# A new fixed order for the pieces of work of all engines in a six-layer attention kernel

## The edit

The five lists are reordered and shifted. The pieces themselves, their instructions, waits and buffers stay; the loop over `n` runs over one more step at each end, because the shifts are larger, and pieces of steps outside the stack are left out as before. Shown are the loop, TensorE's list in full, and the parts of the lists of ScalarE and VectorE around the end of a step. In the new lists `n` and `u` stand one step (four units) further on, so `u - 4` in the new TensorE list is `u` in the old one. The lists of GpSimd and SyncE are reordered in the same manner.

```diff
@@ emit()
-    for n in range(steps.start - 2, steps.stop + 3):
+    for n in range(steps.start - 3, steps.stop + 4):
@@ TensorE: body()
+    unit(scores, u - 6)
+    step(gates, n - 3)
+    step(ups, n - 3)
+    unit(mask_scores, u - 5)
+    step(down, n - 3)
+    unit(spread_keys, u - 5)
+    unit(project_heads, u - 8)
+    unit(mask_scores, u - 4)
+    unit(keys, u - 4)
+    unit(queries, u - 4)
+    unit(heads, u - 7)
+    unit(lengths, u - 4)
+    unit(keys, u - 3)
+    unit(scores, u - 5)
+    unit(some_values, u - 4, 0)
+    unit(queries, u - 3)
+    unit(spread_keys, u - 4)
+    unit(project_heads, u - 7)
+    unit(heads, u - 6)
+    unit(lengths, u - 3)
+    unit(keys, u - 2)
+    unit(scores, u - 4)
+    unit(project_heads, u - 6)
+    unit(queries, u - 2)
+    unit(spread_keys, u - 3)
+    unit(some_values, u - 4, 1)
+    unit(heads, u - 5)
+    unit(lengths, u - 2)
+    unit(some_values, u - 3, 0)
+    unit(project_heads, u - 5)
+    unit(mask_scores, u - 3)
+    unit(scores, u - 3)
+    step(centre, n - 2)
+    unit(spread_keys, u - 2)
+    unit(some_values, u - 3, 1)
+    step(variance, n - 2)
+    unit(keys, u - 1)
+    unit(queries, u - 1)
+    unit(heads, u - 4)
+    step(spread_rstd, n - 2)
+    unit(lengths, u - 1)
     unit(mask_scores, u - 2)
-    step(spread_rstd, n - 2)
-    unit(scores, u - 2)
-    step(gates, n - 2)
-    step(ups, n - 2)
-    step(down, n - 2)
-    unit(mask_scores, u - 1)
-    unit(spread_keys, u - 1)
-    unit(keys, u)
-    unit(queries, u)
-    unit(some_values, u, 0)
-    unit(heads, u - 3)
-    unit(lengths, u)
-    unit(keys, u + 1)
-    unit(scores, u - 1)
-    unit(some_values, u, 1)
-    unit(spread_keys, u)
-    unit(queries, u + 1)
-    unit(some_values, u + 1, 0)
-    unit(mask_scores, u + 1)
-    unit(heads, u - 2)
-    unit(lengths, u + 1)
-    unit(project_heads, u - 4)
-    unit(mask_scores, u)
-    unit(project_heads, u - 3)
-    unit(scores, u)
-    unit(queries, u + 2)
-    unit(spread_keys, u + 1)
-    unit(keys, u + 2)
-    unit(heads, u - 1)
-    unit(project_heads, u - 2)
-    unit(lengths, u + 2)
-    unit(some_values, u + 1, 1)
-    unit(project_heads, u - 1)
-    unit(scores, u + 1)
-    unit(queries, u + 3)
-    step(centre, n - 1)
-    unit(spread_keys, u + 2)
-    step(variance, n - 1)
-    unit(keys, u + 3)
-    unit(heads, u)
-    unit(lengths, u + 3)
@@ ScalarE: body(), the part about the next step's input
...
+    unit(place_past, u - 4)
+    step(guess_deviations, n - 2)
+    unit(square_keys, u - 1)
+    unit(exponentials, u - 3)
+    unit(square_queries, u - 1)
+    unit(place_keys, u - 2)
+    unit(save_values, u - 4)
+    unit(some_values, u - 3, 1)
+    unit(split_weights, u - 1)
+    step(affine, n - 2)
+    unit(guess_lengths, u - 1)
+    step(gates, n - 2)
+    unit(place_own, u - 3)
+    step(next_input, n)
...
-    step(keep_centred, n - 1)
-    step(square_centred, n - 1)
-    unit(split_weights, u + 3)
-    step(guess_deviations, n - 1)
-    unit(some_values, u + 1, 1)
-    unit(square_keys, u + 3)
-    unit(square_queries, u + 3)
-    unit(exponentials, u + 1)
-    unit(save_values, u)
-    unit(place_keys, u + 2)
-    unit(guess_lengths, u + 3)
-    step(affine, n - 1)
-    step(gates, n - 1)
-    unit(place_own, u + 1)
-    step(next_input, n + 1)
...
@@ VectorE: body(), the parts about the end of a step
...
+    step(hide, n - 2)
+    unit(subtract_max, u - 2)
+    step(finish, n - 2)
+    unit(queries_by_token, u - 1)
+    unit(place_own, u - 3)
     unit(normalise_keys, u - 1)
+    step(low_input, n)
...
-    step(hide, n - 1)
-    unit(root_lengths, u + 3)
-    step(finish, n - 1)
-    step(low_input, n + 1)
...
```

More of the change, by code:

```diff
@@ L394, in body @@
             def body(n, u, unit, step):
[L396 to L403, removed]
+                unit(load_parts, u - 10)
+                unit(load_parts, u - 7)
+                unit(keep_past_keys, u - 9)
+                unit(keep_past_keys, u - 7)
+                step(next_rotary, n - 4)
+                unit(keep_past_keys, u - 4)
+                unit(load_parts, u - 5)
+                unit(keep_past_keys, u - 2)
             emit(body, 0)
@@ L924, in body @@
             def body(n, u, unit, step):
+                unit(square_queries, u - 2)
+                unit(exponentials, u - 4)
+                unit(some_values, u - 4, 1)
+                unit(save_values, u - 5)
+                unit(place_keys, u - 3)
+                unit(split_weights, u - 2)
+                unit(guess_lengths, u - 2)
+                unit(some_values, u - 3, 0)
+                unit(place_own, u - 4)
+                step(keep_centred, n - 2)
+                step(square_centred, n - 2)
+                unit(place_past, u - 4)
[12 more added lines that the diff above has]
+                step(next_input, n)
+                unit(exponentials, u - 2)
+                unit(place_past, u - 3)
+                unit(square_keys, u)
+                unit(square_queries, u)
+                unit(place_keys, u - 1)
                 unit(split_weights, u)
                 unit(guess_lengths, u)
+                unit(save_values, u - 3)
+                unit(square_keys, u + 1)
                 unit(place_own, u - 2)
-                unit(some_values, u, 1)
                 unit(place_past, u - 2)
-                unit(square_keys, u + 1)
                 unit(exponentials, u - 1)
                 unit(square_queries, u + 1)
-                unit(split_weights, u + 1)
+                unit(some_values, u, 0)
                 unit(place_keys, u)
@@ L937, in body @@
                 unit(guess_lengths, u + 1)
-                unit(some_values, u + 1, 0)
+                unit(square_keys, u + 2)
                 unit(place_own, u - 1)
                 unit(place_past, u - 1)
[L941 to L949, removed]
-                step(keep_centred, n - 1)
-                step(square_centred, n - 1)
-                unit(split_weights, u + 3)
-                step(guess_deviations, n - 1)
-                unit(some_values, u + 1, 1)
-                unit(square_keys, u + 3)
-                unit(square_queries, u + 3)
-                unit(exponentials, u + 1)
-                unit(save_values, u)
-                unit(place_keys, u + 2)
-                unit(guess_lengths, u + 3)
-                step(affine, n - 1)
-                step(gates, n - 1)
-                unit(place_own, u + 1)
-                step(next_input, n + 1)
[L965 to L971, removed]
+                unit(split_weights, u + 1)
             layer_norm(0)
@@ L1235, in body @@
             def body(n, u, unit, step):
+                unit(query_products, u - 1)
+                unit(transpose_probs, u - 3)
+                unit(queries_by_token, u - 2)
+                unit(maxima, u - 2)
+                unit(root_lengths, u - 1)
+                step(hide, n - 2)
[3 more added lines that the diff above has]
+                unit(place_own, u - 3)
                 unit(normalise_keys, u - 1)
-                unit(queries_by_token, u - 1)
+                step(low_input, n)
+                unit(sum_rows, u - 2)
                 unit(place_keys, u - 1)
-                unit(sum_rows, u - 2)
                 unit(key_products, u)
@@ L1246, in body @@
                 unit(maxima, u - 1)
+                unit(subtract_max, u - 1)
+                unit(key_products, u + 1)
                 unit(place_own, u - 2)
-                unit(subtract_max, u - 1)
                 unit(normalise_keys, u)
+                unit(queries_by_token, u)
+                unit(sum_rows, u - 1)
                 unit(place_keys, u)
-                unit(sum_rows, u - 1)
-                unit(key_products, u + 1)
-                unit(queries_by_token, u)
                 unit(clamp_lengths, u + 1)
@@ L1258, in body @@
                 unit(maxima, u)
+                unit(subtract_max, u)
                 unit(place_own, u - 1)
-                unit(subtract_max, u)
+                unit(key_products, u + 2)
                 unit(normalise_keys, u + 1)
+                unit(sum_rows, u)
+                unit(place_keys, u + 1)
+                unit(clamp_lengths, u + 2)
                 unit(queries_by_token, u + 1)
-                unit(place_keys, u + 1)
-                unit(sum_rows, u)
-                unit(key_products, u + 2)
                 unit(transpose_probs, u)
-                unit(clamp_lengths, u + 2)
+                step(residual, n - 1)
+                unit(root_lengths, u + 2)
                 unit(query_products, u + 2)
-                unit(root_lengths, u + 2)
-                step(residual, n - 1)
                 unit(maxima, u + 1)
                 unit(subtract_max, u + 1)
+                unit(normalise_keys, u + 2)
                 unit(place_own, u)
-                unit(queries_by_token, u + 2)
-                unit(normalise_keys, u + 2)
                 unit(place_keys, u + 2)
@@ L1278, in body @@
```

(27 more changed lines are left out.)

## What the kernel has to compute

```python
def attn_layer(x, Wqkv, qs, ksc, Wo):              # x: 4 x 512 x 128
    q, k, v = heads_of(x @ Wqkv)                    # 16 heads of 64
    q, k = l2norm(q) * qs, l2norm(k) * ksc
    q = q * cos * scale + rotate_half(q) * sin * scale
    k = k * cos / scale + rotate_half(k) * sin / scale
    out = local_attention(q, k, v)                  # window of 32 and the window before it
    return out @ Wo
def ffn_layer(x, g, bln, W1, b1, W2, b2):
    xn = layernorm(x) * g + bln
    a, gate = split(xn @ W1 + b1)
    return a * gelu(gate) @ W2 + b2
def ffn(x):
    for i in range(6):
        x = attn_layer(shift_tokens(x), ...) + x
        x = ffn_layer(shift_tokens(x), ...) + x
x = x + 0.5 * ffn(layernorm(x))
x = x + attention(layernorm(x))
x = x + 0.5 * ffn(layernorm(x))
```

## Baseline

| | before |
|---|---|
| device time, median of 3 (lowest to highest) | 1065.83 us (1064.83 to 1066.74) |
| span of the profiled execution, slowest core | 1064.3 us (8 cores: 1054.5 to 1064.3) |
| TensorE matmul busy | 946.5 us (89%) |
| ScalarE busy | 843.0 us (79%) |
| VectorE busy | 824.3 us (77%) |
| GpSimd busy | 487.3 us (46%) |
| chain that ended last, by engine | PE 63%, ACT 11%, issue 11%, DVE 11% |

### Its profile

One profiled execution on the slowest core, in us unless ns is written; L12 is line 12 of the kernel. 1 busy time (PEld: TensorE's weight loads), 2 busy tenths in 40 slices (PEclk: granted clock), 3 DMA queues, 4 the chain that ended last, 5 costly groups with the idle time before them and its releaser, 6 DMA issues.

```text
span 1064.3 us, 30572 instructions; the slowest of 8 cores (1054.5 to 1064.3 us)
## 1 busy us (share of the span) xinstructions
PE 946.5 (89%) x11104; PEld 715.8 (67%) x11104; DVE 824.3 (77%) x2053; ACT 843.0 (79%) x1936; POOL 487.3 (46%) x463
## 2 busy tenths in 40 slices
PE   2889999999999999999877679999999999999995
PEld 1667767777777677777654457777767777777674
DVE  2788888888888889888724497787877987878782
ACT  2588898989888989889832368888879888888874
POOL 5454636545545545454500154444534544544330
PEclk9999999999999999999988789999989999999896
DMA  8310130040041022022200040040130220310100
GB/s 244 93 29 3 36 87 2 2 119 4 3 102 20 2 63 61 2 61 62 81 1 1 0 116 7 2 121 2 51 72 2 61 62 2 102 21 2 17 7 8
DMA packets 65475, 46.10 MB, mean 43 GB/s; under 512 B 52016, under 2 KB 53808, under 8 KB 65072
## 3 DMA queue, kind: packets, MB, share of 16 engines
q1 hardware_dynamic: 65328, 44.15, 16.3%
HBM read 37.67 MB, written 0.18 MB: 36 GB/s over the span
## 4 chain that ended last, share of the span: by engine, by line
PE 63%; ACT 11%; issue 11%; DVE 11%; DMA 1%; POOL 1%; SPq 1%; DVEq 0%; ACTq 0%; POOLq 0%
PE psum L559 13%; PE psum L597 6%; PE psum L423 6%; PE psum L584 5%; PE psum L433 5%; PE psum L483 4%; PE psum L639 4%; PE psum L486 4%; PE psum L484 3%; ACT squares L854 3%; PE psum L666 2%; PE psum L517 2%; ACT band L835 2%; DVE q_terms L1115 2%; DMA wqk<-w_qk_dram 1%
## 5 line engine op out<-in xcount | busy, mean ns | idle before, releaser
L1351 POOL TENSOR_TENSOR probs<-probs,inv_sum 128x512 f32<-128x512 f32 (+1 forms) x96 | 89.8, 935 | 331.8 <-DVE inv_sum L1076 331.8
L559 PE MATMUL psum<-khat,q_rotated 128*32 128x256 f32 x2608 | 169.0, 389 | 11.8 <-issue 11.8
L483 PE MATMUL psum<-xs,wqk_split 128*128 128x256 f32 (+2 forms) x384 | 123.8, 322 | 28.2 <-ACT xs L784 21.3
L1359 POOL TENSOR_TENSOR k_rotated<-k_terms 128x512 f32<-128x512 f32 (+2 forms) x96 | 107.0, 1115 | 78.3 <-DVE k_terms L1115 78.3
L1366 POOL TENSOR_TENSOR q_rotated<-q_terms 128x512 f32<-128x512 f32 (+2 forms) x96 | 106.9, 1113 | 69.2 <-DVE q_terms L1115 68.9
L559 PEld LDWEIGHTS psum<-khat,q_rotated 128*32 128x32 f32 x2608 | 82.5, 111 | 71.2 <-issue 30.6
L1115 DVE SCALAR_TENSOR_TENSOR k_terms<-psum,vecs,rotary 128x512 f32<-128x512 f32 (+2 forms) x192 | 118.0, 656 | 4.1 <-ACT squares L854 3.9
L1344 POOL TENSOR_TENSOR probs<-probs,inv_q 128x512 f32<-128x512 f32 (+1 forms) x96 | 89.8, 935 | 66.7 <-DVE probs L1106 66.0
L1115 DVE SCALAR_TENSOR_TENSOR q_terms<-psum,vecs,rotary 128x512 f32<-128x512 f32 (+2 forms) x192 | 117.9, 655 | 0.0
L486 PE MATMUL psum<-xs,wqk_split 128*128 128x256 f32 (+2 forms) x384 | 113.1, 294 | 5.3 <-DVE xs L1037 5.3
L820 ACT ACTIVATE band<-probs_t 32x256 f32<-32x256 f32 (+1 forms) x288 | 109.4, 380 | 9.6 <-DVE probs_t L1085 5.5
(11 more groups left out here) (136 smaller groups left out, 2052.5 us busy)
## 6 DMA issues: line engine op xcount, KB each, us to landing
wqk<-w_qk_dram SPq DMA_DIRECT2D x48, 256.0 KB, 5.9
wv<-w_v_dram SPq DMA_DIRECT2D x12, 512.0 KB, 6.0
wo<-w_o_dram SPq DMA_DIRECT2D x12, 512.0 KB, 4.9
khat<-khat SPq DMA_DIRECT2D x48, 128.0 KB, 3.2
rotary<-rot_dram SPq DMA_DIRECT2D x2, 2048.0 KB, 12.1
w<-w_dram SPq DMA_DIRECT2D x12, 341.0 KB, 5.5
w<-w_dram SPq DMA_DIRECT2D x12, 192.0 KB, 6.0
V<-mask_dram SPq DMA_DIRECT2D x1, 768.0 KB, 6.2
```

What stands on the lines that cost most here:

```text
L483: mm(out, high, xs[:, 0, 0:TOK[n]], start=True, stop=False)
L559: last = mm(bank[WIN * q:WIN * (q + 1), j * width:(j + 1) * width], qr[:, ab, WIN * i:WIN * (i + 1)], khat[:, gw, ab, :, WIN * i:WIN * (i ...
```

## On the chip

The edit cost 1.6% of the run time.

The change made the kernel slower: 1082.4 us after against 1066.3 us before (medians of four executions each; ratio 1.0157, 95% interval 1.0141 to 1.0172). The profiled execution after has a span of 1080.2 us. Some executions run at a lower TensorE clock on one or both dies and are left out of the ratios; of the changed order with copies written as reductions (the last experiment) these were two of five, 1080.9 and 1147.4 us, its profile among them (granted clock 0.80, span 1145.6 us), so that only durations and overlaps of VectorE and GpSimd are read from that profile.

The account below looks back on a forecast made before the run. TensorE was taken to bound the kernel inside the stack, busy 95.31 of 100 us. Of at most 38 us of waits, 14 us was taken as gain: 1065.8 - 14 = 1052 us, likely between 1033 and 1074 us.

Parts of the forecast that it names:

- three of the named waits: TensorE's list: work now placed ahead of three of four waits: mask matmul, `spread_keys` with `project_heads`, later `lengths`.
- four waits of 12.7 us in 350 us: TensorE, eight steps: input's high part 4.4 us, low part 1.7, hidden layer 2.7, squares 3.9; 1.6 us a step.
- the new input's two parts: TensorE between `down` and next `keys`: `spread_keys` (1.04 us) and `project_heads` (1.13) exceed the input's 0.76 us a step.
- the hidden layer: TensorE between `ups` and `down`: the mask matmul, some 0.2 us, moves where 2.7 us was waited in eight steps.
- the reason given: TensorE's wait for the squares, 3.9 us: most `lengths` now come later behind the `queries` whose squares they sum.
- the 38 us: The four TensorE waits over 24 steps, at most; a little over a third, 14 us, taken as gain.
- The rival named ahead: TensorE, `spread_keys` to `scores`: shorter distance, 1.5 us wait in 24 steps, giving 1102 us; slower by over 0.2%: 0.27.

## Afterwards

### Why the prediction was wrong

The prediction was 1052 us, within 1033 to 1074 us, and faster with a chance of 0.62; measured were 1082.4 us, 1.57% slower. The main cause of the slowdown is that the new order lets GpSimd hold VectorE's copies: a copy that starts while a GpSimd instruction runs ends only after it, and counts as busy all the while. With every list of the new order kept and only those copies written as one-element reductions, which GpSimd did not hold, the kernel took 1046.7 us in place of 1082.4 us: 36 us less. The two were timed apart, each beside the kernel before: 1.57% slower than it with the copies, 2.4% faster with the reductions.

**Right: TensorE bounded the kernel before, and three of the named waits went.** The prediction said that TensorE was the limit inside the stack, that four waits of 12.7 us in 350 us (the new input's two parts, the hidden layer, the squares) lay on its path, and that the new list puts work ahead of three of them. After the change the waits for the input's high part, the hidden layer and the squares, 11.0 us, were gone from that stretch, and they were gone too when VectorE's copies were moved back ahead of GpSimd's release. No run shows how much of this the work put ahead of them did, and how much TensorE's coming later behind VectorE. For the squares the reason given was read wrongly: counted in pieces from `queries`, `lengths` stands nearer in three units of four (1, 3, 3, 2 pieces between, where there were 2, 3, 4, 5). Counted from the later of `keys` and `queries`, both of whose squares it sums, it stands one piece further off in two units of four. The wait for the input's low part grew from 1.7 to 5.9 us, VectorE being its releaser.

**Wrong: what VectorE gives back.** The prediction said that, as no instruction is added or removed, TensorE's busy time stays and only its waits can change; for TensorE that held (946.5 us before, 939.2 after). Of ScalarE and VectorE it said only that, being near 90% busy, they would give back part of the 38 us as waits elsewhere, 24 us by its sum. That is the step that failed: it put a change in VectorE's own durations at nothing, without a reason. VectorE's own busy time rose from 824.3 to 918.5 us with the same 2053 instructions, and from 87.69 to 95.98 us in the 100 us from 250 to 350 us. The copies of the keys grew from a mean of 394 to 727 ns, the copies of the probabilities from 262 to 588 ns. VectorE became the limit (44% of the chain that ended last, TensorE 27%), and TensorE got new or longer waits for VectorE: 6.5 us for the rows of the layer norm and 4.5 us for the key products (0.8 before) in the 350 us from 150 to 500 us. All its waits listed there rose from 17.6 to 27.0 us, where the prediction had part of 12.7 us going.

**Why the copies grew.** In the old list the two copies of a unit's keys came ahead of the sum of the rows, whose reciprocal releases a GpSimd multiplication. In the new list they come directly behind it in three units of four. The second copy then began while GpSimd ran and ended 0.14 to 0.28 us after GpSimd's end: 1.04 us on average in 72 of 96 cases, against 0.376 us in the others. The same happens to the copy of the probabilities, which in two units of four moved behind the subtraction of the maximum that releases another GpSimd instruction: 68 of 96 began beside a GpSimd instruction, 45 of them beside that one, and took 0.73 us on average, against 0.25 us. The Trainium skill, page "SBUF — State Buffer", section "Who interferes with whom", says that VectorE's copies, where they run in a two-port mode, contend with GpSimd for a shared port pair, and its instructions with two inputs in SBUF with a GpSimd instruction that reads SBUF; whichever issues second is blocked until the first is done, and on trn2 reductions never contend. The traces here agree: copies of 0.376 us became 1.04 us, the subtraction of the new input's low part, with two inputs in SBUF, grew from 412 to 573 ns on average, and the reductions in place of the copies took 585 and 584 ns in the two orders.

**The rival named ahead was not it.** The prediction's way to a slower kernel was the shorter distance from spreading the keys' lengths to the scores, 1.5 us a step or 36 us in all. TensorE's wait for the keys placed by VectorE, at the scores, was 4.1 us in the whole span after.

**The size of the gain.** Forecast were 14 us of a possible 38 us. With the copies written as reductions, the new order gained 1 - 0.9761 = 2.4% of 1066 us, 25 us (14 to 37 us by the interval; 20 us by the medians 1066.3 and 1046.7 us), although the reductions cost VectorE 44 us of busy time in the old order (868.7 against 824.3 us), where they made the kernel 1.95% slower. So a gain of the forecast's size was there to be had; that it came from the waits that the prediction named is not shown. By the medians the kernel with copies was 36 us slower than with reductions (1082.4 - 1046.7).

**What stays open.** How much each of the three waits that went gave was not taken apart, nor was the wait of 3.9 us at the scores, without a releaser in the profile, which the prediction left aside and which is gone after as well. GpSimd's own busy time rose as well, from 487.3 to 501.3 us, and was 487.0 us with the reductions in the new order, so the holding may go both ways; the two directions were not priced apart. In the new order, moving only the copies back ahead of GpSimd's release gave 1076.1 us with an interval of 0.14% to 1.93% above the kernel before, which overlaps the change's own; 20 second copies were still held there, and TensorE's waits for the input's low part (7.3 us) and the rows of the layer norm (6.1 us) stayed, so these two are not shown to come from the held copies. Moving the copies behind the release in the old order gave 1134.6 us, but moved the sum of the rows as well. Exchanging VectorE's list alone priced nothing: the old one among the new lists of the other engines gave 1135.9 us, the new one among their old lists 1206.4 us, both slower than either whole set.

### What to carry to other kernels

Before a reordering is priced by its waits, look in each list at what stands directly behind an instruction that releases GpSimd: a VectorE copy that stood there waited here until GpSimd was done, and the profile shows this as a longer busy copy, not as idle time. So compare the mean duration of each group before and after, not the waits alone; where a group grows with its shapes unchanged, see whether its long instructions end just behind another engine's. Where such a copy can't be moved, a form that is slower alone but isn't held may win: the reductions took 0.58 us against 0.37 us for a copy that began beside no GpSimd instruction, and the kernel still became 36 us faster than with the held ones. In the old order, where fewer copies were held and for less long, the same form made it 1.95% slower.

### What the runs showed of the hardware that had not been expected

A held copy can take several times as long as an undisturbed one: up to 1505 ns, where none of the keys' copies that began beside no GpSimd instruction took over 418 ns. From the view of the tile of the keys on VectorE, after (ns: least, median, most):

```profile
L1154 DVE COPY khat<-k_normed x192: 268/418/1505, 36.9 to 1054.5; 32x512 f32<-32x512 f32 x104, 32x256 f32<-32x256 f32 x48, 32x448 f32<-32x448 f32 x40
```

The median of 418 ns hardly tells of it (393 ns before); the mean went from 394 to 727 ns. VectorE's products of 128x512 elements with one input in PSUM were not held: the 117 that began beside a GpSimd instruction took 736 ns on average, the 78 that met none 743 ns. And lists that are fitted to one another are worth more together than apart: VectorE's old list among four new ones made the kernel 6.4% slower than before, its new list among four old ones 13.1%, while the two whole sets lie 1.6% apart.
